# Loading two weight operands of a Strassen product straight from the f32 weights, with a cast in the transfer

**Profiler page.** The page is one execution under the profiler, slowest core; times in us unless marked ns, Lnnn a source line. Parts: engine busy times, 40 slices in busy tenths (PEclk is TensorE's granted clock), DMA queues, the critical chain, the costliest instruction groups (busy, mean ns, idle before and its releaser), DMA issues.

```text
span 2718.3 us, 30881 instructions; the slowest of 8 cores (2707.4 to 2718.3 us)
## 1 busy us (share of the span) xinstructions
PE 2556.0 (94%) x11793; PEld 1169.8 (43%) x12032; DVE 1289.3 (47%) x1394; ACT 633.8 (23%) x860; POOL 136.2 (5%) x261
## 2 busy tenths in 40 slices
PE   0499999999999999899999999999989999999998
PEld 0244444444444444344444444444434444444443
DVE  7999889354555444545465454554200124200135
ACT  5787776211111111111111111111000001200003
POOL 1011000000000000000000000000000000000001
PEclk9999999999999999999999999999999999999999
DMA  9899767669999999999997887966798668985566
GB/s 196 166 187 201 180 140 135 149 150 231 219 233 222 223 214 227 220 228 214 237 227 163 221 203 209 230 174 183 239 303 292 229 226 283 330 296 230 232 232 217
DMA packets 128496, 590.84 MB, mean 217 GB/s; under 512 B 10208, under 2 KB 10208, under 8 KB 110944
## 3 DMA queue, kind: packets, MB, share of 16 engines
q1 hardware_dynamic: 62160, 386.98, 43.0%
q0 software_dynamic: 37008, 143.15, 32.2%
q10 hardware_dynamic: 29184, 58.72, 9.4%
HBM read 531.67 MB, written 167.77 MB: 257 GB/s over the span
## 4 chain that ended last, share of the span: by engine, by line
PE 78%; DMA 15%; DVE 4%; issue 2%; ACT 1%; SPq 0%; POOL 0%; DVEq 0%; ACTq 0%; POOLq 0%
PE ps L635 28%; PE ps L632 26%; PE ps L662 24%; DMA aw<-hsd 7%; DMA hcd<-ax 5%; DMA yb<-yd 1%; DMA pa<-hcd 1%; DMA bb_s<-bb 1%; DMA out<-ch 1%; DVE S L717 0%; PE ps L610 0%; DMA xt<-x 0%; DVE S L724 0%; DVE S L728 0%; DVE xt L741 0%
## 5 line engine op out<-in xcount | busy, mean ns | idle before, releaser
L635 PE MATMUL ps<-vT,wpk 128*128 128x512 bf16 x4096 | 1555.8, 380 | 9.7 <-ACT vT L966 0.8
L632 PE MATMUL ps<-vT,wpk 128*128 128x512 bf16 x3929 | 1493.3, 380 | 16.8 <-DVE h L786 16.8
L662 PE MATMUL ps<-pb,pa 128*128 128x512 bf16 x3512 | 773.3, 380 | 18.6 <-DMA pa<-hcd 11.7
L632 PEld LDWEIGHTS ps<-vT,wpk 128*128 128x128 bf16 x4096 | 400.8, 98 | 503.3 <-issue 22.6
L635 PEld LDWEIGHTS ps<-vT,wpk 128*128 128x128 bf16 x4096 | 401.1, 98 | 483.2 <-issue 3.4
L662 PEld LDWEIGHTS ps<-pb,pa 128*128 128x128 bf16 x3584 | 351.0, 98 | 440.7 <-issue 19.7
L786 DVE TENSOR_TENSOR h<-sg,ps 128x512 bf16<-128x512 f32 x256 | 175.1, 685 | 650.5 <-ACT sg L997 646.3
L997 ACT ACTIVATE sg<-ps 128x512 f32<-128x512 f32 x256 | 152.4, 596 | 1237.1 <-PE ps L635 1200.4
L818 DVE TENSOR_TENSOR ch<-ch,ps 128x512 f32<-128x512 f32 x64 | 43.8, 684 | 398.3 <-ACT ch L1026 225.6
L559 POOL DMA_DIRECT2D wpk<-gu x208 | 110.0, 534 | 1668.8 <-PE ps L635 1595.2
L1026 ACT COPY ch<-ps 128x512 f32<-128x512 f32 x64 | 36.8, 588 | 366.5 <-PE ps L662 366.5
(11 more groups left out here) (68 smaller groups left out, 1163.9 us busy)
## 6 DMA issues: line engine op xcount, KB each, us to landing
pb<-wdc SPq DMA_DIRECT2D x56, 2048.0 KB, 10.6
wpk<-gu POOLq DMA_DIRECT2D x208, 512.0 KB, 18.3
wf<-wd SPq DMA_DIRECT2D x32, 2048.0 KB, 19.8
wdc<-wo ACTq DMA_DIRECT2D x32, 1792.0 KB, 35.5
pa<-hcd SPq DMA_DIRECT2D x40, 1024.0 KB, 12.6
hsd<-h SPq DMA_DIRECT2D x64, 512.0 KB, 13.5
aw<-hsd SPq DMA_DIRECT2D x32, 1024.0 KB, 21.0
hcd<-aw SPq DMA_DIRECT2D x16, 1536.0 KB, 25.0
```

What stands on the lines that cost most here:

```text
L632: t.matmul(gp[q % 3], wp[:, 256 * k:256 * k + 128], mv, start=(k == 0), stop=(k == KT - 1), skip_group_check=True)
L635: mm = t.matmul(pp[q % 3], wp[:, 256 * k + 128:256 * k + 256], mv, start=(k == 0), stop=(k == KT - 1), skip_group_check=True)
L662: mm = t.matmul(bank[i], pa[n % NPB][:, c * G + rt * 128:c * G + rt * 128 + 128], pb[n % NPB][:, c * HD + q * 512:c * HD + q * 512 + 512], ...
```

**Starting point.**

- time, median of 3: 2729.24 us (2728.08 to 2780.17)
- profiled execution: time; span of its slowest core: 2719.84 us; 2718.3 us
- cores, span: 2707.4 to 2718.3 us
- PE busy: 2556.0 us (94%)
- DVE / ACT / POOL busy: 1289.3 / 633.8 / 136.2 us
- moved by DMA: 590.84 MB, mean 217 GB/s
- granted TensorE clock, cores: 0.993 to 0.995
- wdc stores: 32 of 1792.0 KB
- pb loads: 56 of 2048.0 KB, 10.6 us to landing

**Task.**

```python
x = x + layernorm(attn(layernorm(x), weight, bias, decay))      # two decayed scans along the row
v = layernorm(x)
h = silu(v @ w_gate) * (v @ w_up)                               # 2048 -> 8192
h = sparsify_2to4(h)                                            # keep the 2 largest of each 4
x = x + layernorm(h @ w_down)                                   # 8192 -> 2048
```

**Patch.** M5 and M2 are no longer stored: wdc holds five operands, ScalarE's two casts go, and phase one stores 1,280 KB per block. In phase two GpSimd issues the loads of those pieces (12 to 19 and 40 to 47 of 56) from wd itself, 1,024 rows of 4 KB f32 cast to 2 KB bf16, each after piece n - 5, as before; those of one half of the rows stand together, ahead of its first output store. The store of the hcd sums of unit 63 moves ahead of the first loads of piece 2 and of the last store of h.

```diff
@@ -180,7 +180,9 @@
 NWI = NCH // 2
 W_UNIT = [16 + 46 * k // (NWI - 1) for k in range(NWI)]
 W_AT = {u: k for k, u in enumerate(W_UNIT)}
-WSLOT = {M5: 0, M1: 1, M2: 2, M3: 3, M6: 4, M7: 5, M4: 6}
+WSLOT = {M1: 0, M3: 1, M6: 2, M7: 3, M4: 4}
+NWS = len(WSLOT)
+RAW = {M5: 0, M2: 1}
 
 A_ITEMS = [(17, 0, 3), (20, 0, 4), (23, 0, 0), (26, 1, 0), (29, 0, 1), (32, 1, 1),
            (35, 0, 2), (38, 1, 2), (41, 1, 3), (44, 1, 4), (48, 0, 5), (51, 1, 5),
@@ -194,6 +196,16 @@
 
     _, P, m = A_ITEMS[n]
     return max(UAT[g, sp] for g in (2 * P, 2 * P + 1) for sp in (2 * m, 2 * m + 1))
+
+
+def is_raw(n):
+
+    return n % NPC // NS in RAW
+
+
+def pieces(n, raw):
+
+    return 16 * sum(m % NPB == n % NPB and is_raw(m) == raw for m in range(n + 1))
 
 
 def zc_n(P, p, i):
@@ -224,7 +236,7 @@
     cpk_d = nc.dram_tensor("cpk", [128, 8], F32, kind="ExternalInput").ap()
     eye_d = nc.dram_tensor("eye", [128, 128], BF16, kind="ExternalInput").ap()
     out_d = nc.dram_tensor("out", [R, D], F32, kind="ExternalOutput").ap()
-    wdc_d = nc.dram_tensor("wdc", [PRODS, NS, 128, 8 * HD], BF16, kind="Internal").ap()
+    wdc_d = nc.dram_tensor("wdc", [NWS, NS, 128, 8 * HD], BF16, kind="Internal").ap()
     hc_d = nc.dram_tensor("hcd", [NP, 5, 2 * NS, 128, 4 * G], BF16, kind="Internal").ap()
     hs_d = nc.dram_tensor("hsd", [NG, NSP, 128, 4 * G], BF16, kind="Internal").ap()
     y_d = nc.dram_tensor("yd", [R, D], F32, kind="Internal").ap()
@@ -292,7 +304,7 @@
         junk = AA("junk", D, BF16, R4 + 26624)
 
         wf = [AA(f"wf{i}", 4 * HD, F32, R1 + 20480 * i) for i in range(2)]
-        wo = [AA(f"wo{i}", PRODS * HD, BF16, R1 + 20480 * i + 6144) for i in range(2)]
+        wo = [AA(f"wo{i}", NWS * HD, BF16, R1 + 20480 * i + 10240) for i in range(2)]
         aw = AA("aw", 5 * 4 * G, BF16, R1 + 40960)
         ax = AA("ax", 4 * G, BF16, R4 + 26624)
 
@@ -335,13 +347,12 @@
         d_hs = [sem(f"d_hs{i}") for i in range(3)]
         d_wf = [sem(f"d_wf{i}") for i in range(2)]
         s_wv = sem("s_wv")
-        s_wa = sem("s_wa")
-        s_wb = sem("s_wb")
         d_ws = [sem(f"d_ws{i}") for i in range(2)]
         d_aw = sem("d_aw")
         s_aw = sem("s_aw")
         d_as = sem("d_as")
         d_pb = [sem(f"d_pb{i}") for i in range(NPB)]
+        d_pc = [sem(f"d_pc{i}") for i in range(NPB)]
         d_pa = [sem(f"d_pa{i}") for i in range(NPB)]
         d_yb = [sem(f"d_yb{i}") for i in range(4)]
         d_o = [sem(f"d_o{i}") for i in range(4)]
@@ -453,6 +464,8 @@
             def load_pb(n):
                 p, sc = n % NPC // NS, n % NS
                 b = n % NPB
+                if p in RAW:
+                    return
                 if n >= NPB:
                     piece_done(y, n - NPB)
                 elif n < 4:
@@ -510,7 +523,7 @@
                     if r == 2 and u - 1 in W_AT and W_AT[u - 1] + 2 < NWI:
                         load_wf(W_AT[u - 1] + 2)
                     if r == 3:
-                        if u in A_AT and u < NU - 1:
+                        if u in A_AT:
                             store_aw(A_AT[u])
                         if u == NU - 3:
                             load_pb(0)
@@ -521,7 +534,6 @@
             load_pb(2)
             load_pa(2)
             store_h(NU - 1)
-            store_aw(A_AT[NU - 1])
             load_pa(3)
             load_pb(3)
             load_pb(4)
@@ -580,9 +592,22 @@
                 p.dma_start(out=yb[b][:, :],
                             in_=y_d[i * 128:i * 128 + 128, :]).then_inc(d_yb[b], 16)
 
+            def cast_pb(n):
+
+                m, sc = n % NPC // NS, n % NS
+                b = n % NPB
+                piece_done(p, n - NPB)
+                p.dma_start(out=pb[b].rearrange("p (k c) -> p k c", k=8),
+                             in_=wd_d[8 * sc:8 * sc + 8, :, RAW[m] * HD:(RAW[m] + 1) * HD]
+                             .rearrange("k p c -> p k c")).then_inc(d_pc[b], 16)
+
             load_y(0)
             load_y(1)
             for i in range(NT):
+                if i % 8 == 0:
+                    for n in range(NP * NPC):
+                        if n // NPC == i // 8 and is_raw(n):
+                            cast_pb(n)
                 t = i % 4
                 p.wait_ge(s_oa, 2 * (i + 1))
                 if i < NT - 1:
@@ -674,7 +699,8 @@
                     last = P == NP - 1 and p == M6
                     for sc in range(NS):
                         n = P * NPC + p * NS + sc
-                        t.wait_ge(d_pb[n % NPB], 16 * (n // NPB + 1))
+                        t.wait_ge((d_pc if is_raw(n) else d_pb)[n % NPB],
+                                  pieces(n, is_raw(n)))
                         t.wait_ge(d_pa[n % NPB], 16 * (n // NPB + 1))
                         if last and sc >= NS - 2:
                             continue
@@ -967,20 +993,14 @@
                            ).then_inc(s_vcp, 1)
 
 
-            def cast_w(k):
+            def store_w(k):
 
                 s.wait_ge(s_wv, 3 * k + 3)
-                f, o = wf[k % 2], wo[k % 2]
-                s.copy(o[:, WSLOT[M2] * HD:(WSLOT[M2] + 1) * HD],
-                       f[:, HD:2 * HD]).then_inc(s_wb, 1)
-                s.wait_ge(s_wb, k + 1)
-                s.copy(o[:, WSLOT[M5] * HD:(WSLOT[M5] + 1) * HD],
-                       f[:, 0:HD]).then_inc(s_wa, 1)
+                o = wo[k % 2]
                 m, kk = k // 4, k % 8
-                s.wait_ge(s_wa, k + 1)
                 s.dma_start(out=wdc_d[:, m // 2, :, kk * HD:(kk + 1) * HD]
                             .rearrange("j p c -> p j c"),
-                            in_=o.rearrange("p (j c) -> p j c", j=PRODS)
+                            in_=o.rearrange("p (j c) -> p j c", j=NWS)
                             ).then_inc(d_ws[k % 2], 16)
 
             s.wait_ge(d_cp, 16)
@@ -990,7 +1010,7 @@
                 for i, step in SCA[q]:
                     attn(i, step)
                 if q % 4 == 2 and q // 4 in W_AT:
-                    cast_w(W_AT[q // 4])
+                    store_w(W_AT[q // 4])
                 s.wait_ge(s_gu, q + 1)
                 if q >= 2:
                     s.wait_ge(s_h, q - 1)
```

**After the run.** The edit hardly moved the run time (+0.45%).

The changed kernel takes 2741.54 us, the kernel before 2729.05 us, medians of all 19 runs each. The ratio is 1.0045, with a 95% interval of 1.0025 to 1.0064: slower by about 12 us, where 12 us less were forecast. Executions in which the cores of a die ran at a lower granted clock are left out of the ratios, and of the times given in the experiments.

A forecast was written before the change was run, and what follows sets the result against it. The prediction took TensorE, busy for 94% of the span, to bound the kernel. From 2729 us it took 8 (first phase) and 12 (the turn) and added 8 (waits for raw pieces): 2717 us, range 2692 to 2755.

The forecast's parts named there:

- TensorE sets the pace, only the waits can be won.: Whole kernel: TensorE is busy for 94% of the span; only its waits, the longest 16.8 and 11.7 us, can shrink.
- The smaller stores win half of the 16.8 us.: First phase: stores of 1,280 instead of 1,792 KB ease TensorE's 16.8 us of waits for VectorE's product, winning 8 us.
- The wait of 11.7 us at the turn goes: Early second phase: loads start some 10 us earlier, so TensorE's 11.7 us wait for pa goes; 12 in the sum.
- A raw piece takes 15 us of all engines and its pa 2.7.: Second phase: a raw piece takes 15 us at 7.3 us per MB, with pa about 18, against 13.8 on TensorE.
- The forecast's worst case: Second phase: pieces take 25 to 28 us, each run ends about 75 late; slower by over 2% had chance 0.12.
- Loads of the next product press on the last ones; 4 us for each run of eight.: Second phase, end of each raw run: the next product's loads cause 4 us of waits, 8 us for both runs.
- the demand and the dates: Second phase: first raw piece asked for four pieces (55 us) ahead, so the eighth lands at 144, due at 152.
- the forecast's own 2.58 us per MB: Price of pa loads in the second phase, taken from 22.55 MB moved in 58.1 us in the earlier profile.

**Why the prediction was right or wrong.**

The main cause of the outcome: on core 6 the change makes the stretch up to the down product 19 us shorter and the down product 37 us longer. The weight pieces now fetched from the f32 weights ("raw" pieces, in two runs of eight) are overtaken, at the end of each run, by the loads of the product after them, which share the transfer engines, and TensorE waits. With no raw loads, other stored blocks being fetched in their place, the kernel took 0.9922 times the time of before; with them, but with the later loads held until the eighth raw piece was in, 0.9923; the change as it is, on the same chip and beside the held one, 1.0030. The forecast was 2717 us, a gain of 12; measured were 2741.54, a loss of 12, inside the stated range of 2692 to 2755 and on the wrong side of no change.

- "TensorE sets the pace, only the waits can be won." Right. The gains and the losses are waits of TensorE and the lower clock behind them.
- "The smaller stores win half of the 16.8 us." The mechanism was right, the size too small: all 16.8 us of waits behind VectorE's product went, and the first down matmul started 19.4 us earlier on core 6 (1895.2 instead of 1914.6 us). Half was a guess at how much of the queueing would go. What VectorE waited for h operands between 1,000 and 1,400 us, before the change and after it:

```profile
DVE aw L764 <- DMA aw<-hsd: 54.6, 4, 22.4
```

```profile
DVE aw L790 <- DMA aw<-hsd: 12.9, 3, 8.9
```

With ScalarE's two casts put back the start moved by no more than 2 or 3 us, which leaves the smaller stores as the cause, as the forecast had it; they were not tried by themselves.

- "The wait of 11.7 us at the turn goes": TensorE waits there for an h operand, early in the down product. Mostly wrong: 7.5 us stay. The final store of the h sums is issued 24 us earlier, first before and then after, but TensorE comes 19 us earlier too.

```profile
1974.73 0.36 SPq L446 DMA_DIRECT2D hcd<-aw  x1
```

```profile
1950.73 0.36 SPq L457 DMA_DIRECT2D hcd<-aw  x1
```

The last loads behind that store wait for the last h, which moves with TensorE, so of 24 us only 4 or 5 are a gain. The forecast moved the transfers and left their consumer where it had been.

- "A raw piece takes 15 us of all engines and its pa 2.7." Close. Measured are 13.8 us for the piece (5.19 MB in 81.2% of 42 us), and the same rows fetched from bf16 take 6.6 us. With the 16 pieces fetched from bf16 over the same software queue the kernel took 2703.53 us, so the queue itself costs nothing of note. The forecast's worst case, 2,860 us if a row of 2 KB cost the queue as much as one of 4 KB, did not come: the raw pieces took 6.6 us per MB written, where the gate and up loads with their longer rows had taken 7.3.
- "Loads of the next product press on the last ones; 4 us for each run of eight." This is the step that failed. Measured on core 6: 20 us in the first run (2 and 18) and 11 in the second, 31.6 in all, and 23 to 40 us on the eight cores. The forecast had the demand and the dates: eight raw pieces with their pa in 144 us, the eighth due at 152. It then put 4 us on the loads of the pieces after them, without working these out. Three of those are asked for before the eighth raw piece is due. At the forecast's own 2.58 us per MB one takes 8 us with its pa, 24 in all against the 8 to spare, so an estimate of 16 us late in each run. With the prices measured later (13.8 us for a raw piece, 3.4 for its pa by 3.15 MB in 24.1% of 42 us, 9.4 for a later piece with its pa by 6.72 MB in 59.1% of 34 us) it is 138 and 28 us of work for 152, an estimate of 14 late. The transfer engines serve both queues at once. Between 2,141 and 2,175 us the later pieces, not needed before the raw ones were used, moved 6.72 MB and the raw ones 2.26; with the later ones held, the raw ones moved 4.92 MB in 33 us. The raw pieces alone were in time; with the later ones among them they were not. The Trainium skill, on the page "DMA: Bandwidth & Descriptors", section "Queues, rings and completion order", says that a transfer engine takes turns between the queues that have work for it, a packet at a time. The trace agrees, with 59.1% of the engines' time for the one queue and 43.8% for the other in that stretch, and 936 packets against 1,120 by the profile's count; as a packet of the later pieces carried 7.2 KB and a raw one 2.0 KB, near equal turns gave the later pieces three times the bytes.
- Left out of the sum: the clock. Behind each wait for a raw piece the granted clock is low for some us, down to 0.50, the level of 1.2 GHz, behind the two long ones. The rows of core 6 with the change, behind the wait of 2 us, during and behind the one that ends at 2,175 us, and behind the one that ends at 2,597:

```profile
core 6: us, PE busy (x) PEld busy (x) DVE busy (x) ACT busy (x) POOL busy (x), PEclk, DMA share, GB/s
2143.00:2146.00 3.00, 3.00 (x10) 1.11 (x9) 0.00 (x0) 0.00 (x0) 0.00 (x0) 0.58 1.12 317
...
2157.00:2175.00 18.00, 0.10 (x1) 0.00 (x0) 0.00 (x0) 0.00 (x0) 0.00 (x0) 0.56 1.03 257
2175.00:2177.00 2.00, 1.67 (x5) 0.60 (x6) 0.00 (x0) 0.00 (x0) 0.00 (x0) 0.50 1.07 195
2177.00:2180.00 3.00, 3.00 (x9) 1.15 (x8) 0.00 (x0) 0.00 (x0) 0.00 (x0) 0.55 1.08 170
2180.00:2184.00 4.00, 4.00 (x20) 1.83 (x19) 0.00 (x0) 0.00 (x0) 0.00 (x0) 1.00 0.72 133
...
2597.00:2600.00 3.00, 2.62 (x7) 0.97 (x8) 0.00 (x0) 0.00 (x0) 0.00 (x0) 0.50 0.77 318
```

In the 5 us behind the stall of 18 us 14 matmuls start where some 23 do at 216 ns each, about 2 us lost. TensorE's waits in phase two rose by 29.6 us (31.6 for raw pieces, 2.2 for ScalarE as 5.4 follow 3.2, less 4.2 for pa), its length by 37.3. The 64, 384 and 576 matmuls that follow the three waits for raw pieces took 15.66, 85.18 and 127.22 us, together some 7 us longer than 216 ns for each would make them, which is most of the 7.7 us between.

What stays open is why the first run of eight raw pieces is later than the second, 20 us against 11. The engines are full from 2,000 to 2,060 us, with loads made late at the turn from the first phase to the down product, while the first raw pieces are issued; that this is the reason was not tried.

**What to carry to other kernels.**

When a heavier load is brought into a full stretch, don't only compare its own bytes with the time that is there: ask which transfers of another queue are allowed to start before it has landed, add their time on the engines, and hold those that are needed later. A load that is issued early because its buffer is free takes bandwidth from one that is needed first; here one wait on the issuing engine was worth about 29 us. And where the change moves the consumer earlier, move its dates too before counting a wait as gone.

**What the runs showed of the hardware.**

A transfer from f32 rows of 4 KB to bf16 rows of 2 KB took 6.6 us of all 16 engines per MB written; from bf16 rows of 2 KB, over the same queue, it took 3.1 us. Twice the bytes are read and about twice the time goes: per MB read it is 3.3 us with the cast and 3.1 without, so little is left for the conversion. The number of packets doubled too, but a packet isn't the unit of the price either: the gate and up loads, cast in the transfer as well, took 423 ns of an engine for a packet of 3.6 KB written (7,956 packets in 42.1% of 500 us of 16 engines), the raw pieces 213 ns for one of 2.0 KB (2,565 in 81.2% of 42 us). With only the cast's transfers under way, the kernel that held the later loads back moved 4.92 MB in 96.1% of 33 us, 6.4 us per MB, so the price isn't made by the other queue. The Trainium skill, in the section "SWDGE vs HWDGE vs iDMA" of "DMA: Bandwidth & Descriptors", leaves a cast in a transfer to GpSimd's software queue alone. In these kernels all casts do go over that queue, and none was tried on another; it is how the raw pieces came to a queue of their own, beside which the later loads could pass.
